# A pipelined attention and soft-tree kernel: the tree one slot earlier, three banks for first-pass scores, two for small jobs

## The edit

The tree begins at time 76, one slot earlier. Its level pairs now run in slots 4 to 7, and the last level, 7, no longer stands behind the maxima of its slot but ahead of them, right behind level 6. The first-pass scores rotate through three PSUM banks in place of two, so that TensorE waits for the maxima of the unit three back; since ten units don't divide by three, the bank is counted over all batches. The small jobs rotate through two banks in place of three.

```diff
-MISC_BANKS = 3
+MISC_BANKS = 2
...
-T_TREE = 77
+T_TREE = 76
...
-        smax = [... for i in range(2)]
+        smax = [... for i in range(3)]
...
-                    for k in range(0, LEVELS, 2):
+                    for k in (0, 2, 4, 6, 7):        # VectorE, ahead of the slot's maxima
                         b = st.batch(slot, T_TREE + k // 2)
                         if b:
                             tree_level(b, k)
...
-                            S = smax[n % 2][:, :]
+                            S = smax[(UNITS * b.index + n) % 3][:, :]
...
-                    for k in range(1, LEVELS, 2):
+                    for k in (1, 3, 5):              # VectorE, behind the slot's maxima
...
-                            if n >= 2 or bm.has(1):
-                                pe.wait_ge(max_done, bm.count(UNITS, n - 1))
-                            SM = smax[n % 2]
+                            if n >= 3 or bm.has(1):
+                                pe.wait_ge(max_done, bm.count(UNITS, n - 2))
+                            SM = smax[(UNITS * bm.index + n) % 3]
```

More of the change, by code:

```diff
@@ L173, in sandwich_kernel @@
         misc = [ctx.enter_context(nc.psum_tensor(f"misc{i}", [128, BANK], F32)) for i in range(MISC_BANKS)]
-        smax = [ctx.enter_context(nc.psum_tensor(f"smax{i}", [128, BANK], F32)) for i in range(2)]
+        smax = [ctx.enter_context(nc.psum_tensor(f"smax{i}", [128, BANK], F32)) for i in range(3)]
         sexp = [ctx.enter_context(nc.psum_tensor(f"sexp{i}", [128, BANK], F32)) for i in range(2)]
```

## What the kernel has to compute

```python
# x: (32, 256, 128); 16 heads of 8
x = x + layernorm(attn(layernorm(x)))   # causal softmax attention, projection w_o
x = x + layernorm(ffn(layernorm(x)))
# ffn:
q = x @ Wq.T
gate = sigmoid(q @ routers.T)           # 255 gates
for level in range(8):                  # soft tree: 256 leaf probabilities
    n = 2 ** level
    half = 256 // (2 * n)
    g = gate[:, n - 1:2 * n - 1]
    f = stack([1 - g, g], -1)
    lp = lp * broadcast(f, half)
ret = lp @ leaf_values
out = ret @ Wout_w.T + Wout_b
```

## Where the time went without the edit

| | before |
|---|---|
| median of 3 runs (lowest to highest) | 540.55 us (539.28 to 542.24) |
| profiled execution | 539.7 us, span 537.9 us |
| granted TensorE clock, mean | 0.951 of full |
| TensorE busy | 468.9 us (87%) |
| VectorE busy | 417.4 us (78%) |
| ScalarE busy | 436.1 us (81%) |
| GpSimd busy | 180.9 us (34%) |
| chain that ended last | TensorE 51%, VectorE 33%, issue 7% |

### One profiled run, no edit

How to read it: one execution, slowest core, us unless ns; L and a number is a source line. 1 busy time by engine, 2 the same in 40 slices (tenths; PEclk the granted TensorE clock), 3 DMA queues, 4 the chain that set the end, 5 groups by cost and what they waited for, 6 DMA issues and landing times.

```text
span 537.9 us, 23649 instructions
## 1 busy us (share of the span) xinstructions
PE 468.9 (87%) x9075; PEld 326.4 (61%) x9075; DVE 417.4 (78%) x1468; ACT 436.1 (81%) x1226; POOL 180.9 (34%) x402
## 2 busy tenths in 40 slices
PE   3488888999999999999999999999999999989962
PEld 2355556666666666666666676666666666666641
DVE  2666778888898888888888988888888889877332
ACT  2324688889998888898899998988988999888852
POOL 7000022333333333333333333333333333223341
PEclk9656899999999999999999999999999999999975
DMA  2333333333333333333333333333333333220000
GB/s 78 98 99 101 113 99 96 99 101 104 100 100 102 101 112 111 97 99 101 101 104 100 98 102 102 111 113 101 94 102 103 103 96 94 89 73 14 13 10 20
DMA packets 59586, 49.11 MB, mean 91 GB/s; under 512 B 11090, under 2 KB 53330, under 8 KB 59474
## 3 DMA queue, kind: packets, MB, share of 16 engines
q1 hardware_dynamic: 58480, 47.14, 29.3%
q10 hardware_dynamic: 994, 0.46, 0.3%
HBM read 30.02 MB, written 16.78 MB: 87 GB/s over the span
## 4 chain that ended last, share of the span: by engine, by line
PE 51%; DVE 33%; issue 7%; ACT 3%; POOL 2%; SPq 2%; ACTq 1%; DMA 0%; POOLq 0%; DVEq 0%
PE misc L795 19%; PE smax L795 13%; PE pvps L795 7%; DVE mx L745 6%; DVE tree L686 5%; DVE mx L752 4%; DVE tree L682 4%; DVE mx L740 3%; PE sexp L795 3%; DVE mx L748 3%; PE misc L965 2%; PE misc L952 2%; PE misc L928 2%; DVE onorm L780 2%; DVE right L686 2%
## 5 line engine op out<-in xcount | busy, mean ns | idle before, releaser
L612 ACT ACTIVATE probs<-sexp 128x512 f32<-128x512 f32 x320 | 188.8, 594 | 3.7 <-PE sexp L795 3.0
L740 DVE TENSOR_REDUCE mx<-smax 128x2 f32<-128x512 f32 x128 | 87.8, 688 | 53.2 <-PE smax L795 53.0
L795 PE MATMUL smax<-kd,qs 48*64 48x256 bf16 (+3 forms) x2048 | 126.9, 235 | 0.0
L795 PE MATMUL sexp<-qs,kd 51*64 51x256 bf16 (+3 forms) x2048 | 123.7, 231 | 0.0
L795 PE MATMUL pvps<-probs,vaug 128*32 128x256 f32 (+3 forms) x2048 | 96.7, 307 | 0.0
L795 PE MATMUL smax<-mask,identb 64*64 64x256 bf16 (+1 forms) x640 | 89.3, 276 | 6.1 <-DMA qs<-spill 2.9
L402 POOL TENSOR_TENSOR rstd<-vare,neghalf 128x2 f32<-128x2 f32 x128 | 89.1, 696 | 10.0
L795 PEld LDWEIGHTS smax<-kd,qs 48*64 48x64 bf16 x2048 | 88.5, 110 | 0.5
L795 PE MATMUL sexp<-identb,mask 64*64 64x256 bf16 (+1 forms) x640 | 87.8, 271 | 0.0
L795 PEld LDWEIGHTS sexp<-qs,kd 51*64 51x64 bf16 x2048 | 86.3, 108 | 0.0
L745 DVE TENSOR_REDUCE mx<-smax 128x2 f32<-128x384 f32 x128 | 70.9, 554 | 11.4 <-PE smax L795 11.1
(11 more groups left out here) (110 smaller groups left out, 1000.7 us busy)
## 6 DMA issues: line engine op xcount, KB each, us to landing
spill<-parts SPq DMA_DIRECT2D x32, 384.0 KB, 2.7
kd<-spill SPq DMA_DIRECT2D x64, 96.0 KB
qs<-spill SPq DMA_DIRECT2D x64, 96.0 KB
xin<-in_L_attn_x_dram SPq DMA_DIRECT2D x32, 128.0 KB, 2.6
kd<-spill SPq DMA_DIRECT2D x64, 64.0 KB
qs<-spill SPq DMA_DIRECT2D x64, 64.0 KB
out_dram<-outb SPq DMA_DIRECT2D x32, 128.0 KB, 1.9
kd<-spill SPq DMA_DIRECT2D x64, 32.0 KB
```

What stands on the lines that cost most here:

```text
L612: nc.scalar.activation(probs[b.two][:, n, :], sexp[n % 2][:, :], ACT.Exp, scale=float(DK) ** -0.5).then_inc(exp_done, 1)
L740: nc.vector.tensor_reduce(mx[b.two][:, first:first + 2, 3], S.rearrange("p (h t) -> p h t", h=2), AX_X, ALU.max).then_inc(max_done, 1)
L795: return nc.tensor.matmul(dst, lhsT, rhs, start=start, stop=stop, skip_group_check=True)
```

## Measured

Change in run time: -4.0%.

The changed kernel takes 518.37 us (median of 4 runs, 518.23 to 519.78) against 539.91 us (4 runs, 538.53 to 542.24) of the kernel before: ratio 0.9603, 95% interval 0.9564 to 0.9642, some 21.5 us less. The profiled execution took 519.78 us, its span is 517.9 us; the other three took 518.2 to 518.4 us. TensorE's busy time hardly changed (466.1 us against 468.9), its share of the span rose from 87% to 90%.

A forecast was written before the change was run, and what follows sets the result against it. VectorE (slots 4 to 8, ending in TensorE's wait for the last tree level) and then TensorE were taken to limit each period in turn. Sum: 540.5 - 31 + 11 + 3 = 523.5 us; predicted 523 us, range 512 to 539 us.

The forecast's parts named there:

- main step: End of VectorE's slot 4 to 8 stretch: the change takes away TensorE's wait for the last tree level, 0.97 us per period.
- The full 0.97 us is to be had, 31 us.: Leaf transposes could start when the input transposes end, about 308.4 instead of 309.35 us, saving 31 us over 32 batches.
- VectorE's work stays the same, but the maxima come last.: Slots 4 to 8: VectorE's work is unchanged, but level 7 no longer stands behind slot 8's maxima (0.69 us) or slot 7's.
- The third score bank lets TensorE run ahead of them.: First-pass scores: with a third bank TensorE can run ahead of the maxima that now come last; no separate size given.
- Two new costs, together 0.35 us per period, 11 us.: TensorE's waits around the maxima's transpose and the output transposes: the tanh wait and the later output normalisation add 11 us.
- second half: Output normalisation slides some 0.25 us because tree level 0 waits for the tanh; its transpose slides 0.1 to 0.2 us more.
- first half: With two misc banks slot 5's maxima's transpose waits for the tanh of slot 3's gates; TensorE stands 0.15 to 0.2 us.
- Lost where VectorE and ScalarE come closer to their limit: 3 us.: VectorE and ScalarE, 78% and 81% busy, have room, but 3 us of gain is lost as they near the limit.
- The strongest way to slower: ScalarE reads small-job banks late, TensorE loses over 1 us per period; 1.2 us gives about 548 us; slower by over 0.5%: 0.10.

## Looking back

### Why the prediction was right in its main step, and where it was off

**The main cause of the measured outcome** is that TensorE no longer stands in each period until the last tree level is done. It had waited 0.97 us for it in each of 24 periods; after the change the row is gone and the leaf transposes start 1.08 us earlier behind the input transposes (0.33 us in the mean in place of 1.41, counted from start to start). The tree's move alone, with all banks as before, took 519.54 us; the banks alone took 540.75 us, the same as before. The mean period fell from 14.77 to 14.02 us. (A slot is a twelfth of a period; a misc bank is a PSUM bank for the small jobs, a score bank one for the scores whose maxima VectorE takes.)

**"The full 0.97 us is to be had, 31 us."** Right in mechanism, a little small: 1.08 us. The prediction let the leaf transposes begin where the input transposes' record ends, at 308.4 us; they follow about 0.3 us after the start of those, while that 0.44 us record still runs. That is 34 us over 32 batches.

**"VectorE's work stays the same, but the maxima come last."** Right, and it is what counts, for a reason that the prediction did not have. VectorE waited 37.7 us for scores at L740 between 100 and 430 us and waits 6.5 us now. With one of the two steps undone, the maxima of one slot more stand ahead of level 7, and half of the gain is lost, whichever step it is: 530.07 us with level 7 behind slot 7's maxima, 529.25 us with the tree started at 77 and level 7 ahead of slot 8's. In the first of these most of the loss comes from a hold: a tree operation on 8 columns takes 0.73 us in place of 0.16 beside GpSimd's output sum, and a period takes 14.40 us with it and 13.85 without. In the second a hold of 0.29 us is part of the 0.47 us more that lie ahead of the leaf transposes. The changed kernel has the hold as well, in 17 of 23 periods, and pays 0.02 us for it (13.87 us against 13.85), as level 7 has 0.67 us of slack without it. Nor was VectorE's work quite the same length: the early start moved the hold from an operation on 4 columns, which it made 0.29 us longer in every period, to one on 8 columns in most periods, which it makes 0.57 us longer.

**"The third score bank lets TensorE run ahead of them."** Hardly needed. Without it, with three misc banks, the time is 519.54 us; with two misc banks, 522.33 us. TensorE's idle time in front of the score units between 100 and 430 us was 22.4 us before, and is 23.8 us with the tree's move alone and 22.0 us in the changed kernel.

**"Two new costs, together 0.35 us per period, 11 us."** This term was mis-sized by its second half. The wait for the tanh is there (6.8 us in 20 times), but it falls on a place where TensorE had stood 0.20 us for nothing named (4.6 us in 23 times between 100 and 450 us), so gates to maxima's transpose grew from 1.90 to 2.06 us only: 0.16 us, 5 us in all, and that is the first half as predicted. The second cost, the later normalisation of the output, is not there at all: from the maxima's transpose to the output transposes it is 1.38 us before and after. The normalisation does end later, 3.20 us after the gates' start in place of 3.09. But TensorE, held up by the tanh, comes to the output transposes 0.16 us later too and starts them 0.24 us behind the normalisation, before 0.19. The sum counted both delays, and the larger covers the smaller. Where the third misc bank takes the wait for the tanh away, the second cost can be seen by itself: the output transposes follow the normalisation by 0.15 us and start 1.45 us behind the maxima's transpose, 0.07 us later, where 0.1 to 0.2 were predicted.

**"Lost where VectorE and ScalarE come closer to their limit: 3 us."** The loss is there, about 5 us, and it isn't theirs. TensorE waits 5.2 us between 100 and 430 us for the DMAs that stack Q and K, 0.2 us before the change. The train of them in SyncE's queue, in the kernel before and after the change:

```profile
306.53 0.72 SPq L360 DMA_DIRECT2D kd<-spill  x1
...
313.38 0.29 SPq L363 DMA_DIRECT2D qs<-spill  x1
```

```profile
292.45 0.72 SPq L360 DMA_DIRECT2D kd<-spill  x1
...
299.31 0.29 SPq L363 DMA_DIRECT2D qs<-spill  x1
```

It takes 7.1 us both times, and the last one has landed 2.3 us after its issue ends where TensorE waits longest for it in the changed kernel, and 2.6 us in the run with GpSimd's output sum made later. Before, the train ended at 313.67 us, and TensorE came to the next batch's first score unit at 317.35 us: 3.7 us for the landing. After, it ended at 299.60, and TensorE comes to that unit at 302.35: 2.75 us. The shorter period has eaten the slack. Most of these waits are 0.2 to 0.3 us and vanish in the wait for the tanh behind them. The mean from gates to maxima's transpose, 2.16 us in place of 2.06, puts the loss at 0.10 us a period, 3 us in all. More than half of that is in one long period of 16.59 us: two of the twelve issues took 1.59 and 1.52 us there, and TensorE stood 1.73 us. Behind this its granted clock was 0.64 from 374 to 376 us and 0.51, the lower of its two levels (1.2 of 2.4 GHz), from 376 to 378 us, and 1.00 again after that; the other pieces of the long period are 1.4 us longer, another 0.06 us in the mean, 2 us in all. The profiled execution, in which this was seen, took 1.3 to 1.6 us more than the other three; whether they have such a period isn't shown.

**The sum**, with the measured terms: 540.5 - 34 + 5 + 5 = 516.5 us, against 518.4 measured; predicted were 523.5. The rest, 2 us, is that not all 32 batches run in full periods. From the first gates to the 27th the two profiled executions differ by 19.6 us, ahead of that by 1.9 us more, and in the last five intervals the changed kernel is 1.5 us slower: 20.0 us between the spans. The strongest way to slower (ScalarE late with every small job) did not happen: apart from the tanh no small job has a row of waiting for ScalarE.

### What to carry to other kernels

When one engine's in-order work ends in something that another waits for, look at what stands ahead of it and isn't needed for it; moving that behind costs nothing as long as its own reader has slack. Two delays that hang on the same event are one delay: put each on the timeline of the engine that pays before adding them. Read a slack in many periods and not in one: here the period that was looked at had 0.67 us, and three in four had next to none. When a period gets shorter, look for the chain whose length doesn't shrink with it (here a train of DMA issues): its slack is what the gain is paid from, and delaying anything ahead of it in the same queue turns it into the limit.

### What the runs showed of the hardware

A VectorE operation with two SBUF operands was held here by a GpSimd operation with two SBUF operands. With level 7 behind slot 7's maxima, the tree operation on 8 columns that began 0.03 us after GpSimd's sum took 0.73 us; both ended within 0.03 us of each other. In the mean over 32 it took 464 ns, against 160 ns in the kernel before. But the kernel before has the hold too, on another operation and in every period:

```profile
304.54 0.73 POOL L442 TENSOR_TENSOR outb<-x,retn 128x256 f32<-128x256 f32 x1
...
304.85 0.43 DVE L682 SCALAR_TENSOR_TENSOR tree<-u,tree 128x4 f32<-128x4 f32 x1
```

Unheld, an operation on 4 columns takes 0.15 us. Maxima, which read one operand from PSUM, weren't held (0.69 us beside the sum, below; 0.68 us in the mean of the kernel). In the changed kernel two periods in a row show both outcomes:

```profile
290.46 0.76 POOL L442 TENSOR_TENSOR outb<-x,retn 128x256 f32<-128x256 f32 x1
290.47 0.16 DVE L686 SCALAR_TENSOR_TENSOR tree<-u,tree 128x8 f32<-128x8 f32 x1
290.55 0.69 DVE L740 TENSOR_REDUCE mx<-smax 128x2 f32<-128x512 f32 x1
```

```profile
304.30 0.73 POOL L442 TENSOR_TENSOR outb<-x,retn 128x256 f32<-128x256 f32 x1
304.32 0.73 DVE L686 SCALAR_TENSOR_TENSOR tree<-u,tree 128x8 f32<-128x8 f32 x1
```

A few nanoseconds decide. In the four kernels whose tree starts at 76 and whose GpSimd work is unchanged, the tree operation was never held where its record starts up to 9 ns behind that of GpSimd's sum, and the sum then took 0.75 to 0.77 us in place of 0.73; from 15 ns on it always was; between them both happen.

Such a block shows as a long operation, not as a wait: the list of waits is silent on it. The Trainium skill, "SBUF — State Buffer", section "SBUF: two separate sides", says that VectorE operations with two SBUF inputs and GpSimd operations that read SBUF take the shared ports as an exclusive lock for the whole instruction, the first to start holding it. The trace agrees with 0.73 us against 0.16 us for the same operation.

A second thing: in SyncE's queue, twelve DMA issues in a row took 7.1 us, the larger ones 0.65 to 0.72 us each, with the next starting some 0.05 us later; half of a period goes by in issuing alone.
